# Attention product rows ordered by element, and two group transfers under way

### What is the reference?

```python
q, k, v = heads(h @ Wq), heads(h @ Wk), heads(h @ Wv)        # layer 0: k, v by a latent of 32, with rope
scores = einsum("bhqd,bhkd->bhqk", q, k) / sqrt(8)
attn = softmax(where(causal, scores, -inf))                  # float32
x = x + gate * (einsum("bhqk,bhkd->bhqd", attn, v) @ Wo)
...                                                          # routed experts follow
```

### Which lines change?

The rows of a block of 24 partitions are ordered element first, part second, so that the DRAM side of each KS, QS and KD transfer has an outermost dimension of 8 and a second of 3 (before, 24 for KS, 3 for QS, 3 for KD). The KD load is three transfers in place of one. The transfer of zeros into the shift rows goes last and is left out for group 1 of the first layer. At most two transfers of a group are under way, for group 1 too (one before). The semaphore counts follow. The planner's LOAD_US goes from 32 to 27 and its SECOND_IN from 86 to 66.

```diff
--- before.py
+++ after.py
@@ -65,7 +65,7 @@
 RELUS = 3
 DIFF_LEAD = 3
 CLOCK = 2330.
-LOAD_US = 32.
+LOAD_US = 27.
 KD_IN = 22.
 
 
@@ -111,7 +111,7 @@
 LANES = 1
 SWITCH = 0.
 BEAM, SAME, SPREAD = 60, 10, 1.
-SECOND_IN = 86.
+SECOND_IN = 66.
 ACT_EXP, DVE_MAX, RELU_US = .07, .075, .466
 
 
@@ -858,7 +858,6 @@
 
 
 Q_LOADS, K_LOADS = 9, 3
-LOADS = 1 + 3 + 3 + 1
 
 
 def store(sp, m, L, dram, i, cols, done):
@@ -900,22 +899,33 @@
         dram[f"kd_parts{L}"].tensor, g * GH * CH, [[0, 3], [H * CH, 3 * HD], [1, GH * CH]])).then_inc(done, 16)
 
 
-def load_group(eng, m, L, dram, g, done, before, under_way=2):
-
-    row = lambda t: t.rearrange("p j t -> p (j t)")
-    zero = bass.AP(dram["zrow"].tensor, 0, [[T, 2 * GH], [0, GH], [1, T]])
-    moves = [(m.QS[g % 2][SHIFT0:SHIFT0 + 2 * GH], zero)]
+def group_loads(L, g, z):
+
+    return (9 + (L > 0 or g > 1) + 1 - z) // 2
+
+
+def loads_before(L, g, z):
+
+    return sum(group_loads(l, h, z) for l in range(L + 1) for h in range(1, NG) if h % 2 == g % 2 and (l, h) < (L, g))
+
+
+def load_group(eng, m, L, dram, g, done):
+
+    p, row = g % 2, lambda t: t.rearrange("p j t -> p (j t)")
+    moves = []
     for a in range(3):
         rows = slice(3 * a * HD, 3 * (a + 1) * HD)
-        moves.append((row(m.KS[g % 2][rows]), bass.AP(dram[f"k_parts{L}"].tensor, g * GH * T, [[H * T, 3 * HD], [1, GH * T]])))
-        moves.append((row(m.QS[g % 2][rows]), bass.AP(dram[f"q_parts{L}"].tensor, (a * P + g * GH) * T,
-                                                      [[0, 3], [H * T, HD], [1, GH * T]])))
-    moves.append((row(m.KD[g % 2][0:9 * HD]), bass.AP(dram[f"kd_parts{L}"].tensor, g * GH * CH,
-                                                      [[0, 3], [H * CH, 3 * HD], [1, GH * CH]])))
+        moves.append((row(m.KS[p][rows]), bass.AP(dram[f"k_parts{L}"].tensor, g * GH * T, [[H * T, HD], [P * T, 3], [1, GH * T]])))
+        moves.append((row(m.QS[p][rows]), bass.AP(dram[f"q_parts{L}"].tensor, (a * P + g * GH) * T,
+                                                  [[H * T, HD], [0, 3], [1, GH * T]])))
+    for a in range(3):
+        moves.append((row(m.KD[p][3 * a * HD:3 * (a + 1) * HD]), bass.AP(dram[f"kd_parts{L}"].tensor, g * GH * CH,
+                                                                         [[H * CH, HD], [P * CH, 3], [1, GH * CH]])))
+    if L > 0 or g > 1:
+        moves.append((m.QS[p][SHIFT0:SHIFT0 + 2 * GH], bass.AP(dram["zrow"].tensor, 0, [[T, 2 * GH], [0, GH], [1, T]])))
     for n, (dst, src) in enumerate(moves):
-        if n >= under_way:
-            z = n - under_way
-            eng.wait_ge(done[z % 2], 16 * (before * LOADS // 2 + z // 2 + 1))
+        if n >= 2:
+            eng.wait_ge(done[n % 2], 16 * (loads_before(L, g, n % 2) + n // 2))
         eng.dma_start(dst, src).then_inc(done[n % 2], 16)
 
 
@@ -957,7 +967,6 @@
         s_ = m.sem
         weights_in = s_("weights_in")
         kq_loaded = [[s_(f"kq_loaded{p}_{z}") for z in range(2)] for p in range(2)]
-        loads_before = lambda g: L * (1 + g % 2) + (g + 1) // 2 - 1
         v_copied = [s_(f"v_copied{p}") for p in range(2)]
         st_ready = [s_(f"st_ready{i}") for i in range(2)]
         exp_done = [s_(f"exp_done{i}") for i in range(2)]
@@ -1043,7 +1052,7 @@
                         g.wait_ge(pool_set, 5 + z)
                     g.dma_start(KS[1][SHIFT0:SHIFT0 + 2 * GH], dram["zo"]).then_inc(s_("ones_in1"), 16)
                 g.wait_ge(shift_set[1], 16 * (L * (NU // 4) + 1))
-                load_group(g, m, L, dram, 1, kq_loaded[1], loads_before(1), 1)
+                load_group(g, m, L, dram, 1, kq_loaded[1])
                 if L == 0:
                     g.memset(VS[1][:], 0.).then_inc(pool_set, 1)
                     g.wait_ge(pool_set, 7)
@@ -1052,7 +1061,7 @@
                 copy_values(1)
                 for gg in range(2, NG):
                     g.wait_ge(av_done, 2 + SB + LAST[gg - 2] + 1)
-                    load_group(g, m, L, dram, gg, kq_loaded[gg % 2], loads_before(gg))
+                    load_group(g, m, L, dram, gg, kq_loaded[gg % 2])
                     copy_values(gg)
 
             @block.tensor
@@ -1083,7 +1092,7 @@
                                         pe.wait_ge(first_in[z], 16 * first_count[z])
                             elif u == FIRST_UNIT[gg]:
                                 for z in range(2):
-                                    pe.wait_ge(kq_loaded[p][z], 16 * (LOADS // 2) * (loads_before(gg) + 1))
+                                    pe.wait_ge(kq_loaded[p][z], 16 * (loads_before(L, gg, z) + group_loads(L, gg, z)))
                             if L == 0 and u == FIRST_UNIT[gg] and gg < 2:
                                 pe.wait_ge(s_(f"ones_in{gg}"), 16)
                         if kind == "diff" and k == DIFFS[0]:
```

### Where does the old version spend its time?

The page is one execution under the profiler, slowest core; times in us unless marked ns, Lnnn a source line. Parts: engine busy times, 40 slices in busy tenths (PEclk is TensorE's granted clock), DMA queues, the critical chain, the costliest instruction groups (busy, mean ns, idle before and its releaser), DMA issues. The chain is left out here.

```text
span 1306.7 us, 40041 instructions
## 1 busy us (share of the span) xinstructions
PE 1133.7 (87%) x16626; PEld 592.4 (45%) x16627; DVE 824.1 (63%) x2700; ACT 830.8 (64%) x1185; POOL 253.1 (19%) x267
## 2 busy tenths in 40 slices
PE   5878999999999996298358999999999999779993
PEld 4433334454445544276123434454444553546662
DVE  5885768776768743511557777777767861564554
ACT  4446797899797784143326878899787887323331
POOL 2560100000000000277260000100100000135672
PEclk9688999999999997599678999999999999689997
DMA  4422003202200000221361311500300000011123
GB/s 147 151 51 79 24 19 82 60 22 59 64 3 6 4 3 2 47 53 53 102 158 33 92 47 49 130 4 4 88 3 4 5 5 3 11 32 40 47 48 113
DMA packets 42316, 63.67 MB, mean 49 GB/s; under 512 B 9808, under 2 KB 32624, under 8 KB 41008
## 3 DMA queue, kind: packets, MB, share of 16 engines
q1 hardware_dynamic: 29200, 31.80, 8.4%
q0 software_dynamic: 11936, 27.63, 8.2%
q10 hardware_dynamic: 1008, 1.77, 0.8%
HBM read 45.20 MB, written 14.91 MB: 46 GB/s over the span
## 5 line engine op out<-in xcount | busy, mean ns | idle before, releaser
L1191 ACT ACTIVATE probs_at<-st 128x1024 f32<-128x1024 f32 (+3 forms) x640 | 554.4, 902 | 100.1 <-PE st L1126 48.5
L1126 PE MATMUL st<-qs,ks 128*32 128x512 bf16 (+3 forms) x5120 | 369.7, 351 | 13.0 <-DMA qs<-shrow_at 7.4
L1093 PE MATMUL mx<-ks,qs 128*32 128x512 bf16 (+3 forms) x4096 | 336.2, 352 | 29.5 <-DMA ks<-k_parts 6.2
L1144 PE MATMUL av<-probs_at,vs 128*32 128x512 f32 (+3 forms) x2560 | 296.3, 530 | 1.3 <-issue 0.9
L1217 DVE CUSTOM_DVE_ANT_0 junk_at<-mx,maskN 128x384 f32<-128x384 f32 (+3 forms) x512 | 242.0, 486 | 57.1 <-PE mx L1093 53.2
L1213 DVE CUSTOM_DVE_ANT_0 relu_at<-mx,relu_at 128x512 f32<-128x512 f32 x256 | 176.8, 690 | 106.2 <-PE mx L1093 103.4
L1093 PEld LDWEIGHTS mx<-ks,qs 128*32 128x32 bf16 x4096 | 113.4, 96 | 230.5 <-DVE mxp_at L1217 59.8
L1126 PEld LDWEIGHTS st<-qs,ks 128*32 128x32 bf16 x5120 | 138.1, 97 | 128.1 <-ACT probs_at L1191 43.6
L1215 DVE TENSOR_REDUCE mxp_at<-mx 128x1 f32<-128x512 f32 x256 | 176.3, 689 | 25.6 <-PE mx L1093 24.1
L1180 ACT ACTIVATE relu_at<-mx 128x512 f32<-128x512 f32 x256 | 154.7, 604 | 54.3 <-PE mx L1093 48.6
L1502 POOL DMA_INDIRECT taken<-table,token x71 | 68.3, 962 | 236.8 <-DVE token L1477 207.9
(11 more groups left out here) (288 smaller groups left out, 1152.3 us busy)
## 6 DMA issues: line engine op xcount, KB each, us to landing
ks<-k_parts POOLq DMA_DIRECT2D x18, 384.0 KB, 5.7
qs<-q_parts POOLq DMA_DIRECT2D x18, 384.0 KB, 9.4
weights<-in_w_dram SPq DMA_DIRECT2D x16, 256.0 KB, 4.0
back<-eo SPq DMA_DIRECT2D x8, 512.0 KB, 5.6
kd_at<-kd_parts POOLq DMA_DIRECT2D x8, 288.0 KB, 6.7
table<-rows SPq DMA_DIRECT2D x8, 260.0 KB, 4.7
weights<-in_dw_dram SPq DMA_DIRECT2D x3, 576.0 KB, 6.2
weights<-in_gw_dram SPq DMA_DIRECT2D x3, 528.0 KB, 6.6
```

The lines of the kernel that those rows point to most:

```text
L1093: mm = pe.matmul(buf[z:z + 32, 0:w], QS[p][:, j, (4 * Q + qb) * P + z:(4 * Q + qb) * P + z + 32], keys, start=True, stop=True, tile_positi ...
L1126: mm = pe.matmul(st[half][z:z + 32, y, off:CH], KS[p][:, j, kb * P + z:kb * P + z + 32], QS[p][:, j, Q * CH + off:(Q + 1) * CH], start=Tru ...
L1144: mm = pe.matmul(avb[32 * j:32 * j + 32, off:CH], VS[p][:, kb, j, :], probs[:, s % 2, j, off:CH], start=kb == 0, stop=kb == TPC * Q + 3, t ...
L1191: act.activation(probs[:, s % 2, 2 * half:2 * half + 2, off:CH], st[half][:, :, off:CH], ACT.Exp, scale=SCALE).then_inc(exp_done[half], 1)
```

### How fast was the old version?

| | |
|---|---|
| median of 3 runs | 1306.35 (1301.50 to 1307.87) |
| profiled execution: time, span | 1308.51, 1306.7 |
| mean granted TensorE clock | 0.933 |
| PE busy | 1133.7 (87%) |
| ACT busy | 830.8 (64%) |
| DVE busy | 824.1 (63%) |
| POOL busy | 253.1 (19%) |
| ks<-k_parts by GpSimd's queue | 18 transfers, 384 KB, 5.7 from issue to landing |
| qs<-q_parts by GpSimd's queue | 18 transfers, 384 KB, 9.4 |
| kd_at<-kd_parts by GpSimd's queue | 8 transfers, 288 KB, 6.7 |

### What happened to the run time?

About level: a run takes 0.34% less time than it did.

| | before | changed |
|---|---|---|
| median of 20 runs each | 1304.41 | 1300.35 (1296.49 to 1305.09) |
| ratio | | 0.9966, 95% interval 0.9954 to 0.9978 |
| profiled span | 1306.7 | 1301.7 |
| turn of unit 2 to its first scores, layer 1 / layer 2 | 9.53 / 4.12 | 3.88 / 4.13 |
| turn of unit 2 to the next evacuated sums, layer 1 / layer 2 | 16.42 / 8.74 | 8.49 / 8.74 |

The account below looks back on a forecast made before the run. TensorE was taken to bound the kernel in both attention stages. About 5 us from the first layer's stall and slow clock, 1 from the second layer and some 1 from small gaps made 7 us: 1299 us, range 1289 to 1309.

Parts of the forecast that it names:

- shorter transfers as such bring nothing: Both attention stages: TensorE is busy nearly throughout, so only its idle and slow-clock stretches can give time; no separate size.
- only the shift stall of group 1's load counts: First layer: four of six group transfers hide behind TensorE; group 1's is the exception, with 5.23 us of idling.
- Group 1's transfers in about 25 us in place of 44: Group 1's load: even rows and two transfers under way shorten it, nearly over when the third unit's shift is sent.
- 5.2 us of idle time and 2.4 us of slow clock: First layer, TensorE at the third unit's shift: both losses recoverable, two thirds counted on, about 5 us.
- Half of a 2.1 us wait in the second layer: Second layer, TensorE: taken as the same shift wait as in the first layer, half counted on, 1 us.
- The planner told of group 1 sooner, and its maxima as filler: Planner: told group 1 is there 20 us sooner, group 1's maxima become filler for TensorE; no separate size.
- the 1 us from small gaps: TensorE's small gaps: some 1 us expected from them in the sum of 7 us.
- The way to the other side, stalls in both layers at about 1314 us: Two transfers ahead of a shift, or order waiting on an absent group, stall both layers; slower by over 0.5%: 0.14.

### Why was the prediction right, and where a step of it missed?

The forecast was 1299 us (7 less than 1306.35, range 1289 to 1309, faster by over 0.5% the likeliest); measured was 1300.35 us, 4.4 us or 0.34% less by the ratio. The direction and the range held; the size was about two thirds of the forecast, and the time fell in the band within 0.5% that had the second chance.

The main cause: in the kernel before, a group transfer is on its way when a small transfer is sent in the first layer, the one that carries the softmax shift of unit 2 (the third 512 queries of the first four heads), and the shift lands late. TensorE idled 5.23 us and ran the next stretch at the lower clock (granted clock 0.50). From the unit's turn (the transposes that make its shift row) to the next evacuated sums, a fixed later place of TensorE's stream, it took 16.42 us in place of the undisturbed 8.74. The change gets the large transfers of group 1 (the next four heads) out of the way just before that moment (8.49 us there). With the kernel before only pausing group 1's load until the shift had landed, the ratio was 0.9965, the same as the change's 0.9966; with the changed kernel's transfers held back so that two went out within 0.75 us of the shift, it was 1.0071.

Point by point:

- **That shorter transfers as such bring nothing, and that only the shift stall of group 1's load counts: right.** With the load paused over the shift, its last transfer went out at 143.03 us, no sooner than before, at no cost.
- **Group 1's transfers in about 25 us in place of 44, nearly over at the shift: right.** It was 26.4 us. Both parts, the even rows and two transfers under way, belong to it. Two under way with the old rows spanned 25.8 us, but the last QS transfer went out 0.55 us after the turn and both layers stalled in the one trace; that kernel gained nothing (ratio 1.0023, 0.9992 to 1.0053). Even rows with one under way gave a ratio of 1.0000, with stalls of 2.85 and 2.69 us.
- **5.2 us of idle time and 2.4 us of slow clock: the mechanism was right, the term was read from one trace.** A second trace of the kernel before shows 5.0 us lost in that stretch in place of 7.7. The mean, 6.3, is nearer to the 4.4 measured. The forecast counted on two thirds, 5, which came close, but nothing was given for the two thirds: that it came so close is in part luck.
- **Half of a 2.1 us wait in the second layer: this step failed.** The prediction called it "the same wait". It is the shift of unit 0 at 685.37 us, 20 us before the first transfer of group 1, and it is there after the change too (2.7 us). At unit 2 the second layer had no stall before: 4.12 us from turn to scores, 4.13 after. A wait row names a line and a source, not the unit; its place in time had to be looked up.
- **The planner told of group 1 sooner, and its maxima as filler: this failed altogether.** The planner gives the same order of all 1160 items with the old constants and the new; it does not place group 1's maxima earlier. The change of constants is without effect, and with it the 1 us from small gaps had no ground. In the two traces such gaps do differ, by 0.5 to 1.6 us here and there and both ways, "issue" in the wait rows; what causes them stays open.
- **The way to the other side, stalls in both layers at about 1314 us: it did not happen in the changed kernel, but it is a real mechanism.** The changed kernel's transfers held until the turn gave 1315.68 us, with stalls of 6.37 and 5.14 us. The changed kernel avoids it by timing, and by little: its last large transfer had landed 1.0 us before the shift was sent in the first layer and 1.2 us in the second.

So two of the 7 us forecast had no ground, and the stretch at the shift carries the rest. By the traces that stretch is worth 6.3 to 6.6 us, by the measured times 4.4 to 4.6; the difference is within the scatter of single traces and is not explained further.

The profiles alone would have misled on the size. The changed kernel's profiled execution was 5.36 us behind at the turn of unit 2, mostly from a longer wait for the KD load of group 0 (2.5 us against 0.6), a slow clock behind it and a gap of 1.55 us, and it made up 7.9 in the stall. In four traces of kernels with the old rows that turn is at 115.82, 121.86, 118.49 and 119.09 us, in four with the new rows at 121.18, 115.92, 117.70 and 121.92, so this part is scatter.

Why a transfer on its way sometimes delays the shift and sometimes not: in the second layer of the kernel before, a QS transfer was issued at 727.52, 0.75 us ahead of the turn, took about 10 us, and the shift came in time (4.12 us from turn to scores, in both traces). In the first layer one issued at 116.09 delayed it by 5 us. The packets of the transfers show what differs. The shift transfer moves as 32 packets of 1 KB, the only ones here between 512 B and 2 KB, so the count under 2 KB less the count under 512 B gives them. First layer of the kernel before, 117 to 119.5 and 119.5 to 125.3 us, then the kernel with the load paused, 120.5 to 122.5 us:

```profile
DMA packets 201, 0.22 MB, mean 86 GB/s; under 512 B 124, under 2 KB 152, under 8 KB 195
DMA packets 246, 0.69 MB, mean 120 GB/s; under 512 B 31, under 2 KB 35, under 8 KB 228
DMA packets 61, 0.08 MB, mean 38 GB/s; under 512 B 8, under 2 KB 40, under 8 KB 61
```

Paused, all 32 go at once. In the kernel before, 28 go at once (152 less 124) and 4 are left for later (35 less 31), one after the other between 122.5 and 124.9 us; the scores start at 125.35. The second trace has 28 and 4 as well, and in the second layer all 32 go at once in both. So the shift is not slowed as a whole: a few of its packets wait, and TensorE waits for the last. Behind a transfer with 8 outermost rows more of them are late, 20 or 24 of 32 (even rows with one under way, and the changed kernel's transfers held until the turn, in either layer).

The Trainium skill, "DMA: Bandwidth & Descriptors", section "Why a DMA increments its semaphore by 16 and not by 1", says that a transfer uses as many of the 16 DMA engines as the largest number up to 16 that divides the slowest dimension of both sides (with an exception for some copies of GpSimd's), that GpSimd's take consecutive engines from a rotating start, and SyncE's the lowest-numbered ones. By that rule the shift transfer (8 rows) is on the lower eight with 4 packets each, a QS transfer with 3 outermost rows is on 3 engines that may or may not be among them, and one with 8 is on 8 in a row that may share any number of them. The traces agree in the counts: late packets come in fours (0 or 4 beside one QS transfer with 3 outermost rows, 12 in the trace with two under way and the old rows, 20 or 24 as above), and a QS transfer with 3 outermost rows, alone from 105 to 110 us, kept 0.20 of the 16 engines busy, where 3 of 16 is 0.19. The traces do not name the engines, so that the late packets shared theirs with the group transfer is inferred from these counts and not seen.

### What carries over to other kernels?

A background load costs nothing by its length and much by its moment: look for the small transfer that the busiest engine waits for, and keep large transfers from being issued in the microseconds before it and until it has landed; a pause of the load on the small transfer's semaphore gave here all that new layouts and counts gave. When a change alters constants of a planner or scheduler, compare the instruction order first: equal order means that this part is nothing, and that two traces can be subtracted instruction by instruction. Find the time of a wait before counting it as the same wait as another.

### What did the runs show of the hardware?

- From turn to scores, with the 32 KB shift transfer between them, TensorE took 3.9 to 4.1 us with nothing or only small pieces under way; 5.9 to 7.6 us behind one 384 KB transfer with 8 outermost rows; 9.4 and 10.7 us with two of these issued within 0.75 us of the shift; and 4.1, 7.5 or 9.5 us behind one with 3 outermost rows, depending on which one it was.
- A small transfer beside a large one was held up in part of its packets, not as a whole: of its 32, 28 moved at once and 4 up to 5.7 us later in the kernel before, 8 or 12 at once and 24 or 20 later beside transfers with 8 outermost rows.
- A QS transfer was slower with 3 outermost rows than with 8 when nothing else of the group was under way: 7.4 us to the next issue (103.61 to 111.05) against 5.8 (99.38 to 105.16). For KS, 24 outermost rows and 8 were nearly alike: 5.1 us (98.53 to 103.61) and 5.3 (94.11 to 99.38).
- Each stall of TensorE of 2.7 to 7.9 us at this shift was followed by a stretch at the lower of its two clock levels (granted clock 0.50, 1.2 GHz); behind the one of 1.6 us the granted clock was 1.00. In the kernel before the slow stretch added about 2.3 us (16.42 less 9.53 from scores to sums, against 8.74 less 4.12).
